# Hand-written engine orders and PSUM slots of a fused attention and Hadamard-FFN kernel, laid out anew

## The chip, the cores and the metric

The kernel runs on one core of a Trainium2 chip. That core has five engines that run side by side, each with its own instruction stream: TensorE (PE) for matmuls, VectorE (DVE), ScalarE (ACT), GpSimd (POOL), and SyncE (SP), which here only issues DMAs. They meet by semaphores. The metric is the device time of one execution in microseconds. The kernel before takes 1901.56 us (median of three runs, 1901.25 to 1902.65).

## The reference

Input x is 8 sequences of 512 tokens of width 512. Each goes through attention with compressed keys and values and rotary parts (16 heads of width 32), and then through an FFN in which fast Walsh-Hadamard transforms stand ahead of the up and down projections, each as a "sandwich" of layer norms:

```python
x = x + layernorm(attn(layernorm(x)))
x = x + layernorm(ffn(layernorm(x)))

# attn: c_kv, c_q = x @ W_dkv + b, x @ W_dq + b          (width 128)
#       k = rotary(x @ W_kr + b),  v = c_kv @ W_uv + b,  q = rotary(c_q @ W_qr + b)
#       softmax(q k / sqrt(32)) v, then @ W_o + b
# ffn:  x = fwht(x * SU_ug) / 64
#       up, gate = x @ W_up.T * scale, x @ W_gate.T * scale   (width 2048)
#       x = fwht(silu(gate) * up * SU_dp) / 64
#       x @ W_down.T * scale
```

## The kernel before

Every product is made of fp16 halves: a number is split into an upper and a lower fp16 part, and three of the four products of parts are summed in PSUM. Splitting is a large share of what the other engines do: ACT writes the upper part, DVE or POOL the lower. The Hadamard transforms are folded into the weights once, at the start, so the FFN of a batch is only `gate`, `up` and `down` matmuls.

The work of a batch is cut into small steps, and each engine has its own list of steps, written out by hand as text. There are three lists for each engine: `FRONT` (weight preparation, the attention of batch 0 and the first part of batch 1), `ORDER` (one cycle, run six times, in which the attention of batch b lies beside the FFN of the batch before and, at its end, the start of the next attention) and `BACK` (the rest). A token such as `gate.7@-1` means step `gate` number 7 of batch b - 1. `run` (in the listing below) walks the three lists and calls for each token the small function of that name in the engine's block, which waits for its semaphores and issues its instructions. So the text alone sets the order on each engine; there is no scheduler.

PSUM has eight banks. Banks 0 to 2 rotate among the attention's steps: the sets `MIDDLE` and `UPPER` put a step into bank 1 or 2, all others go into bank 0. From the order of PE's list the tables `CYCLE`, `FRONT_PRED` and `BACK_PRED` derive which step used a bank last, and so whose reader must have finished. Banks 5 and 6 hold `gate` and `up`, in pairs that DVE's `gelu` step reads, and `gate.29` waits for `gelu.27`.

Steps that are named below, with the lines of the engine functions:

- Weights: SP reads a chunk of a weight for its maxima (`ldx`, L662) and again for the split (`raw`, L675). DVE takes maxima (`mx`, L1241), `wput` and `wget` (L679, L683) carry them through memory so that all partitions see them, DVE makes the scales (`dsc`, L1396). ACT scales a chunk and writes its upper half (`cut`, L1082 and L1090), POOL its lower half (`cut`, L1577, four instructions). PE's `dy` (L828, 32 matmuls) and `dz` (L840) mix W_down, DVE finishes the lower halves (`dyl` L1420, `dzl` L1425), SP stores the result (`dst`, L688).
- Attention: PE projects (`proj`, L921 and L929), DVE multiplies by the rotary table (`proj`, L1485), POOL adds (`proj`, L1596), ACT and POOL write the halves (`tk` L1170, `tok` L1601), SP turns them into k and q with a transposing DMA (`stk`, `stq`: `stack`, L745). `smax` (L939) makes scores for the maxima (DVE L1494), `st` (L950) the scores for the exponentials (ACT `exp` L1179, `exq` L1185, `exr` L1190; lower halves `low` on POOL L1608 and DVE L1509), `av` (L961, L964) the weighted sum, `v` (L908; ACT L1159) the values.
- The next batch's x: SP loads (`xl`, L710), POOL writes the lower half of the normalized tile (`xn`, L1590).
- FFN: `gate` and `up` (L1003, 12 matmuls each), ACT `tanh` (L1210), DVE `gelu` (L1540, L1542), `hid` (ACT L1215, POOL L1636), `down` (L1028, 6 matmuls).
- `warm` (L787) are matmuls without a result that PE runs where it would wait.

Step numbers: `smax.2.0` is group 2 of the heads, score 0. `cut.0` to `cut.3` are the four chunks of W_down.

Of the kernel before, what the change touches and what calls it, by code (L numbers as in the profile page):

```python
# [66 lines left out]
        up.11@-1 st.30 st.31 proj.3.1 down.9@-1 av.3.0 st.32 st.33 gate.12@-1 up.12@-1 st.34 gate.13@-1 av.3.1
        st.35 up.13@-1 down.10@-1 st.36 down.11@-1 st.37 st.38 gate.14@-1 up.14@-1 st.39 smax.3.0 av.4.0
        smax.3.1 smax.3.2 smax.3.3 down.12@-1 gate.15@-1 smax.3.4 smax.3.5 c.1@1 smax.3.6 st.40 up.15@-1 av.4.1
        st.41 c.0@1 proj.0.0@1 smax.3.7 smax.3.8 gate.16@-1 up.16@-1 st.42 smax.3.9 smax.3.10 down.13@-1  # L70
        smax.3.11 down.14@-1 smax.3.12 smax.3.13 gate.17@-1 smax.3.14 st.43 smax.3.15 up.17@-1 st.44 st.45
        proj.0.1@1 down.15@-1 gate.18@-1 st.46 st.47 up.18@-1 av.5.0 gate.19@-1 st.48 st.49 av.5.1 st.50
        up.19@-1 proj.1.0@1 gate.20@-1 up.20@-1 smax.0.0@1 smax.0.1@1 down.16@-1 smax.0.2@1 down.17@-1
        smax.0.3@1 st.51 smax.0.4@1 down.18@-1 down.19@-1 st.52 st.53 smax.0.5@1 gate.21@-1 st.54 up.21@-1 st.55
        st.56 av.6.0 gate.22@-1 smax.0.6@1 av.6.1 st.57 up.22@-1 gate.23@-1 smax.0.7@1 down.20@-1 smax.0.8@1
        up.23@-1 smax.0.9@1 smax.0.10@1 down.21@-1 st.58 smax.0.11@1 gate.24@-1 st.59 st.60 up.24@-1 gate.25@-1
        st.61 st.62 up.25@-1 down.22@-1 st.63 proj.1.1@1 av.7.0 smax.0.12@1 gate.26@-1 smax.0.13@1 smax.0.14@1
        up.26@-1 smax.0.15@1 down.23@-1 av.7.1 v.0@1 v.1@1 v.2@1 gate.27@-1 down.24@-1 v.3@1 up.27@-1 down.25@-1
        st.0@1 st.1@1 gate.28@-1 up.28@-1 st.2@1 st.3@1 gate.29@-1 o.0 st.4@1 up.29@-1 smax.1.0@1 down.26@-1
        gate.30@-1 smax.1.1@1 st.5@1 o.1 smax.1.2@1 down.27@-1 up.30@-1 smax.1.3@1 gate.31@-1 smax.1.4@1  # L80
        up.31@-1 st.6@1 st.7@1 o.2 av.0.0@1 proj.2.0@1 smax.1.5@1 down.28@-1 down.29@-1 smax.1.6@1 smax.1.7@1
# [6 lines left out]
        hid.4@-1 exp.16 exr.8 exp.17 exq.8 exp.18 exr.9 tanh.5@-1 exp.19 exq.9 exp.20 exr.10 yn.2@-1 tanh.6@-1
        exp.21 exq.10 xn.0@1 hid.5@-1 hid.6@-1 tanh.7@-1 exp.22 exp.23 hid.7@-1 exr.11 exq.11 tanh.8@-1 exp.24
        exp.25 exq.12 xn.1@1 norm.1 exr.12 tk.3.0 hid.8@-1 tanh.9@-1 exp.26 exp.27 exq.13 exp.28 hid.9@-1 exr.13  # L90
        exr.14 tanh.10@-1 exp.29 exq.14 xn.2@1 exp.30 exp.31 exr.15 norm.2 exq.15 tanh.11@-1 exp.32 hid.10@-1
        exp.33 exr.16 hid.11@-1 tk.3.1 exq.16 xn.3@1 tanh.12@-1 exp.34 exp.35 exq.17 exr.17 yl.1@-1 tanh.13@-1
        hid.12@-1 exp.36 exr.18 exp.37 exq.18 exp.38 exr.19 exp.39 exq.19 yn.3@-1 norm.3 tanh.14@-1 c.1@1 exp.40
        hid.13@-1 hid.14@-1 exr.20 c.0@1 tanh.15@-1 exp.41 exq.20 norm.4 exp.42 exr.21 tk.0.0@1 tanh.16@-1
        hid.15@-1 exp.43 exq.21 exp.44 exp.45 exq.22 exr.22 tanh.17@-1 exp.46 exp.47 exq.23 exr.23 tk.0.1@1
        exp.48 exp.49 exq.24 hid.16@-1 hid.17@-1 exp.50 tanh.18@-1 exr.24 exr.25 fe.0@-1 tanh.19@-1 fe.1@-1
        hid.18@-1 norm.5 hid.19@-1 tanh.20@-1 exp.51 tk.1.0@1 exq.25 exp.52 exr.26 exp.53 exq.26 exp.54
        hid.20@-1 exp.55 exq.27 exr.27 exp.56 tanh.21@-1 exr.28 exp.57 exq.28 hid.21@-1 tanh.22@-1 tanh.23@-1
        exp.58 exr.29 hid.22@-1 hid.23@-1 exp.59 exq.29 tanh.24@-1 exp.60 norm.6 exr.30 exp.61 exq.30 exp.62
        tanh.25@-1 exp.63 exq.31 hid.24@-1 exr.31 hid.25@-1 v.0@1 v.1@1 v.2@1 tanh.26@-1 v.3@1 tanh.27@-1  # L100
        tk.1.1@1 hid.26@-1 norm.7 fo.0@-1 exp.0@1 exp.1@1 exq.0@1 exr.0@1 exp.2@1 exp.3@1 exr.1@1 hid.27@-1
        tanh.28@-1 exq.1@1 exp.4@1 exr.2@1 tanh.29@-1 oe.0 exp.5@1 hid.28@-1 exq.2@1 oe.1 exp.6@1 hid.29@-1
# [5 lines left out]
        smax.1.15 mtok.1 norm.0 yn.2@-1 gelu.3@-1 gelu.4@-1 low.6 low.7 xs.0@1 xs.1@1 ys.3@-1 low.8 gelu.5@-1
        low.9 low.10 xn.0@1 smax.2.0 smax.2.1 gelu.6@-1 smax.2.2 smax.2.3 smax.2.4 gelu.7@-1 smax.2.5 smax.2.6
        smax.2.7 smax.2.8 smax.2.9 smax.2.10 xn.1@1 norm.1 xs.2@1 low.11 proj.3.0 gelu.8@-1 smax.2.11 smax.2.12  # L110
        low.12 smax.2.13 smax.2.14 gelu.9@-1 smax.2.15 xs.3@1 mtok.2 low.13 low.14 xn.2@1 norm.2 proj.3.1
        gelu.10@-1 gelu.11@-1 low.15 yn.3@-1 xn.3@1 low.16 gelu.12@-1 low.17 norm.3 low.18 smax.3.0 low.19
        gelu.13@-1 smax.3.1 smax.3.2 smax.3.3 smax.3.4 gelu.14@-1 smax.3.5 smax.3.6 c.1@1 low.20 norm.4 c.0@1
        smax.3.7 smax.3.8 proj.0.0@1 gelu.15@-1 smax.3.9 smax.3.10 low.21 smax.3.11 smax.3.12 smax.3.13
        smax.3.14 smax.3.15 gelu.16@-1 mtok.3 proj.0.1@1 gelu.17@-1 fs.0@-1 low.22 fs.1@-1 low.23 fe.0@-1
# [1569 lines left out]
```

## Time and profile before

| | us |
|---|---|
| median of three runs (1901.25 to 1902.65) | 1901.56 |
| the profiled execution | 1900.29 |
| its span on the core | 1898.5 |
| PE busy in the span | 1831.3 (96%) |
| DVE, ACT, POOL busy | 1253.2, 1136.6, 944.0 |
| mean granted clock of TensorE | 0.994 |

The profiled execution takes 1.8 us more than its span, which lie outside the recorded instructions. Five lists of busy time tell little by themselves here, as the stages differ: the start, where weights are split and mixed beside the first attention, and the body of six equal cycles. The time is read by stage: the windows first, then what ends PE's idle time in a window, then the rows of the engine that it waited for.

### The profile page before, as it was taken

The page shows a single profiled execution, that of the slowest core. Times are in us where ns is not written, and L with a number is a line of the kernel's source. Part 1 is how long each engine was busy: PE and PEld are TensorE (multiplying, and loading weights), DVE is VectorE, ACT ScalarE, POOL GpSimd, SP SyncE. Part 2 cuts the span into 40 slices and gives each one's busy share as a digit, 9 for nine tenths or more (in the row PEclk, how much of TensorE's full clock was granted, in tenths as well). Part 3 has the DMA queues.
Part 4 walks back from the last instruction along what each step waited for, and adds up shares of the span by engine and source line. Part 5 has one row for each costly group of instructions (what it writes and reads, how often), then busy time and mean ns, then how long its engine had stood idle before and what let it go on. Part 6 is the DMA issues. An engine that isn't in the chain of part 4 may idle for free.

```text
span 1898.5 us, 46307 instructions
## 1 busy us (share of the span) xinstructions
PE 1831.3 (96%) x18248; PEld 1286.3 (68%) x18248; DVE 1253.2 (66%) x2669; ACT 1136.6 (60%) x2003; POOL 944.0 (50%) x1026
## 2 busy tenths in 40 slices
...
GB/s 238 253 156 146 129 71 50 116 134 74 84 143 124 98 73 95 146 112 79 96 145 119 100 68 127 138 94 64 116 136 127 79 80 144 91 84 79 106 95 84
DMA packets 351960, 213.16 MB, mean 112 GB/s; under 512 B 284160, under 2 KB 285440, under 8 KB 350720
## 3 DMA queue, kind: packets, MB, share of 16 engines
...
## 4 chain that ended last, share of the span: by engine, by line
PE 88%; ACT 4%; POOL 2%; DVE 2%; issue 2%; DMA 2%; SPq 0%; POOLq 0%; ACTq 0%; DVEq 0%
PE ps L1003 36%; PE ps L1028 18%; PE ps L950 6%; PE ps L939 5%; PE ps L961 5%; PE ps L929 5%; PE ps L995 4%; PE ps L964 3%; PE ps L840 2%; PE ps L898 2%; POOL up_w L1577 1%; PE ps L828 1%; PE ps L908 1%; ACT p_hi L1179 1%; PE ps L921 1%
## 5 line engine op out<-in xcount | busy, mean ns | idle before, releaser
L1179 ACT ACTIVATE p_hi<-ps,exp_scale 128x512 f16<-128x512 f32 x512 | 344.3, 690 | 247.4 <-PE ps L950 247.0
L1494 DVE TENSOR_REDUCE mx<-ps 128x1 f32<-128x512 f32 x512 | 335.9, 686 | 152.3 <-PE ps L939 149.4
L1608 POOL TENSOR_TENSOR p_lo<-p,p_hi 128x512 f16<-128x512 f32 x256 | 296.5, 1158 | 274.7 <-ACT p L1185 223.8
L1003 PE MATMUL ps<-x2T,gate_w 128*128 128x256 f16 x3072 | 377.4, 273 | 0.0
L1003 PE MATMUL ps<-x2T,up_w 128*128 128x256 f16 x3072 | 377.3, 273 | 0.0
L1028 PE MATMUL ps<-room 128*128 128x512 f16 x1536 | 367.7, 379 | 0.0
L1003 PEld LDWEIGHTS ps<-x2T,gate_w 128*128 128x128 f16 x3072 | 298.4, 98 | 58.8 <-issue 4.0
L1003 PEld LDWEIGHTS ps<-x2T,up_w 128*128 128x128 f16 x3072 | 299.2, 98 | 50.2 <-issue 1.9
L1636 POOL TENSOR_TENSOR room<-room 128x256 f16<-128x256 f32 x256 | 172.2, 676 | 300.3 <-ACT room L1215 298.7
L1509 DVE TENSOR_TENSOR p_lo<-ps,p_hi 128x512 f16<-128x512 f32 x256 | 173.8, 687 | 171.3 <-ACT ps L1190 138.9
L1028 PEld LDWEIGHTS ps<-room 128*128 128x128 f16 x1536 | 148.6, 97 | 155.3 <-POOL room L1636 1.0
L1210 ACT ACTIVATE room<-ps,half_gate 128x256 f32<-128x256 f32 x256 | 121.9, 477 | 120.7 <-PE ps L1003 117.7
L1540 DVE SCALAR_TENSOR_TENSOR room<-room,ps 128x256 f32<-128x256 f32 x256 | 106.3, 415 | 129.4 <-ACT room L1210 129.0
L1215 ACT ACTIVATE room<-room 128x256 f16<-128x256 f32 x256 | 104.8, 417 | 145.1 <-PE ps L1028 117.2
L939 PE MATMUL ps<-kT,qT 96*128 96x512 f16 x512 | 171.3, 387 | 9.7 <-DMA qT<-tok 4.5
L1185 ACT ACTIVATE p<-ps,exp_scale 128x512 f32<-128x512 f32 x256 | 177.7, 694 | 1.2 <-POOL p_lo L1608 0.9
L950 PE MATMUL ps<-qT,kT 128*128 128x256 f16 x1024 | 171.6, 273 | 5.6 <-DVE mx L1494 1.8
L1190 ACT ACTIVATE ps<-ps,exp_scale 128x512 f32<-128x512 f32 x256 | 169.2, 668 | 2.1
L950 PEld LDWEIGHTS ps<-qT,kT 128*128 128x128 f16 x1024 | 93.6, 98 | 59.0 <-issue 11.3
L1581 POOL TENSOR_TENSOR rs<-ve,mhalf 128x1 f32<-128x1 f32 x128 | 69.8, 552 | 102.6 <-DVE ve L1446 93.0
L1514 DVE RECIPROCAL nsc<-ps 128x256 f32<-128x256 f32 x64 | 112.1, 1751 | 5.6 <-POOL oT L1614 3.1
L1542 DVE SCALAR_TENSOR_TENSOR room<-ps,room 128x256 f32<-128x256 f32 x256 | 108.7, 424 | 8.8
...
## 6 DMA issues: line engine op xcount, KB each, us to landing
room<-down_mid SPq DMA_DIRECT2D x256, 256.0 KB, 3.0
...
x2T<-in_W_gate SPq DMA_DIRECT2D x5, 1024.0 KB, 5.4
gate_w<-in_W_down SPq DMA_DIRECT2D x4, 1024.0 KB, 5.9
```

The source lines that it names most:

```text
L939: nc.tensor.matmul(work[k], qT[0:STACK, g % 2, t, h, :], kT[0:STACK, g % 2, :, h, :], start=True, stop=True).then_inc(sm_filled.sem, 1)
L950: mm = nc.tensor.matmul(work[k][:, hh * HALF:(hh + 1) * HALF], kT[:, g % 2, kt, 2 * j + hh, :], qT[:, g % 2, 2 * qh:2 * qh + 2, 2 * j + hh ...
L1003: mm = nc.tensor.matmul(ffn_ps[i % 2][:, half * HALF:(half + 1) * HALF], weights[:, chunks[j // 4], kt, pw, j % 4 * P:(j % 4 + 1) * P], x2 ...
L1028: mm = nc.tensor.matmul(down_ps[t], hid[:, i % 2, ph, t * P:(t + 1) * P], wr[:, i % WB, pw, :], start=j == n == 0, stop=j == NJ - 1 and n ...
L1179: nc.scalar.activation(hi_buf(b, U)[:, 2 * j:2 * j + 2, :].rearrange("p h q -> p (h q)"), work[k], ACT.Exp, scale=exp_scale[:, 0:1]).then_ ...
L1185: nc.scalar.activation(p32[:], work[k], ACT.Exp, scale=exp_scale[:, 0:1]).then_inc(p_right.sem, 1)
L1190: nc.scalar.activation(work[k], work[k], ACT.Exp, scale=exp_scale[:, 0:1]).then_inc(p_left.sem, 1)
L1210: nc.scalar.activation(act[:, i % 2, :], ffn_ps[i % 2][:, 0:HALF], ACT.Tanh, scale=half_gate[:, 0:1]).then_inc(tanh_done.sem, 1)
L1494: nc.vector.tensor_reduce(mx[:, t, h:h + 1], work[k], AX.X, ALU.max).then_inc(sm_freed.sem, 1)
L1509: nc.vector.tensor_tensor(lo, work[k], hi, ALU.subtract).then_inc(st_freed.sem, 1)
L1608: nc.gpsimd.tensor_tensor(lo, p32[:], hi, ALU.subtract).then_inc(p_low.sem, 1)
L1636: nc.gpsimd.tensor_tensor(hid[:, i % 2, 1, :], act[:, i % 2, :], hid[:, i % 2, 0, :], ALU.subtract).then_inc(h_lo.sem, 1)
```

## The change

The tables `ORDER`, `FRONT` and `BACK` of all five engines, and `MIDDLE` and `UPPER`, are written anew. The functions that issue instructions, the buffers, the semaphores and the waits inside each function are the same; the file is two lines shorter, so a line of a function stands two lines higher after. The diff is table text throughout:

```diff
 ORDER = dict(
     PE="""
-        st.13 gate.4@-1 st.14 up.4@-1 st.15 down.1@-1 av.1.0 gate.5@-1 down.2@-1 st.16 st.17 av.1.1 st.18
...
+        gate.7@-1 smax.2.0 smax.2.1 up.7@-1 smax.2.2 smax.2.3 smax.2.4 down.4@-1 down.5@-1 smax.2.5 smax.2.6
...
```

In numbers of steps a cycle is what it was (PE 258, ACT 235, DVE 186, POOL 120, SP 67). It now begins at `gate.7` instead of `st.13`, so PE's `FRONT` grows from 341 to 361 steps and `BACK` shrinks from 286 to 266, and the six cycles lie later by these 20 steps. Inside the cycle neighbours have changed places. One step of the cycle has another PSUM bank. On ACT, for one, `tanh.27` stood right behind `v.3` and ahead of `tk.1.1`, and now stands behind `exp.0`, `tk.1.1`, `exp.1` and `exr.0`; on PE `gate.29` follows `st.2` instead of `st.3`. In `FRONT` steps of all engines have moved. ACT's `tk.2.1` stood behind `exp.16` and `exp.17` and now stands ahead of both; DVE's bias rows (`arow`) stand ahead of `c.1` instead of behind it. Three places in `FRONT`, on POOL and SP:

POOL in the start, where the lower halves of the attention weights (`att_w`), the rotation sums (`ra`), the halves of k and q (`tok`) and the lower halves of W_down (`up_w`, eight instructions are two chunks) follow each other. Before:

```order
L1571 TENSOR_TENSOR att_w<-gate_w,att_w 128x512
L1596 TENSOR_TENSOR ra<-ra,rb 128x512
L1577 TENSOR_TENSOR up_w<-gate_w,up_w 128x512 x8
L1601 TENSOR_TENSOR tok<-ra,tok 128x16x32
L1577 TENSOR_TENSOR up_w<-gate_w,up_w 128x512 x8
L1596 TENSOR_TENSOR ra<-ra,rb 128x512
L1581 TENSOR_TENSOR rs<-ve,mhalf 128x1
L1608 TENSOR_TENSOR p_lo<-p,p_hi 128x512
L1590 TENSOR_TENSOR nhl<-xa,nhl 128x512
```

After:

```order
L1569 TENSOR_TENSOR att_w<-gate_w,att_w 128x512
L1575 TENSOR_TENSOR up_w<-gate_w,up_w 128x512 x8
L1594 TENSOR_TENSOR ra<-ra,rb 128x512
L1575 TENSOR_TENSOR up_w<-gate_w,up_w 128x512 x8
L1599 TENSOR_TENSOR tok<-ra,tok 128x16x32
L1588 TENSOR_TENSOR nhl<-xa,nhl 128x512
L1594 TENSOR_TENSOR ra<-ra,rb 128x512
L1606 TENSOR_TENSOR p_lo<-p,p_hi 128x512
L1599 TENSOR_TENSOR tok<-ra,tok 128x16x32
```

The first two chunks have moved ahead of the rotation sum of group 1, the other two ahead of `tok`, and the `xn` of the next batch (`nhl`) ahead of the first `p_lo`.

SP in the start, from the read of W_down's first chunk (`gate_w`) to the first stack of q, with the reads of weights for their maxima (`oT`, `x2T`) and the maxima through memory (`max_mid`). Before:

```order
L675 DMA gate_w<-in_W_down 128x2048
L662 DMA oT<-in_W_up 128x4x512
L679 DMA max_mid<-room 128x3
L710 DMA xa<-in_x 128x512
L683 DMA ot<-max_mid 128x384
L675 DMA gate_w<-in_W_down 128x2048
L745 DMA_TRANSPOSE kT<-tok 128x16x128
L710 DMA xa<-in_x 128x512
L745 DMA_TRANSPOSE qT<-tok 128x16x128
```

After:

```order
L708 DMA xa<-in_x 128x512
L673 DMA gate_w<-in_W_down 128x2048
L677 DMA max_mid<-room 128x3
L673 DMA gate_w<-in_W_down 128x2048
L681 DMA ot<-max_mid 128x384
L743 DMA_TRANSPOSE kT<-tok 128x16x128
L708 DMA xa<-in_x 128x512
L660 DMA oT<-in_W_up 128x4x512
L743 DMA_TRANSPOSE qT<-tok 128x16x128
```

The read of W_up's first chunk for its maxima (`oT<-in_W_up`) has moved from the second row to just ahead of the stack of q. The second chunk of W_down (`gate_w`) stands ahead of the read of the maxima instead of behind it. The load of the next batch's first x tile (`xa`) has moved to the front.

SP later in the start, from the first stores of the mixed W_down (`down_mid`) to the third group's stacks of k and q. Before:

```order
L679 DMA max_mid<-room 128x4
L688 DMA down_mid<-room 128x1024 x2
L683 DMA yn<-max_mid 128x512
L688 DMA down_mid<-room 128x1024 x2
L745 DMA_TRANSPOSE qT<-tok 128x16x128
L723 DMA_TRANSPOSE xT<-nhl 128x8x128
L688 DMA down_mid<-room 128x1024
L745 DMA_TRANSPOSE kT<-tok 128x16x128
L745 DMA_TRANSPOSE qT<-tok 128x16x128
L710 DMA xa<-in_x 128x512
```

After:

```order
L677 DMA max_mid<-room 128x4
L686 DMA down_mid<-room 128x1024 x4
L681 DMA yn<-max_mid 128x512
L743 DMA_TRANSPOSE qT<-tok 128x16x128
L721 DMA_TRANSPOSE xT<-nhl 128x8x128
L743 DMA_TRANSPOSE kT<-tok 128x16x128
L743 DMA_TRANSPOSE qT<-tok 128x16x128
L686 DMA down_mid<-room 128x1024
L721 DMA_TRANSPOSE xT<-nhl 128x8x128
```

The fifth store stood between the transposed x tile (`xT`) and the stacks of k and q, and now stands behind both.

## Rows read from the trace of the kernel before

**Rows 1.** The page, busy time of each engine, share of the span, instructions.

```profile
PE 1831.3 (96%) x18248; PEld 1286.3 (68%) x18248; DVE 1253.2 (66%) x2669; ACT 1136.6 (60%) x2003; POOL 944.0 (50%) x1026
```

**Rows 2.** Windows: stretch, length; busy PE, PEld, DVE, ACT, POOL; clock, DMA share, GB/s.

```profile
27.00:82.00 55.00, 44.22 (x233) 19.73 (x232) 45.41 (x101) 40.38 (x45) 35.70 (x32) 0.88 0.88 255
82.00:140.00 58.00, 50.95 (x664) 37.73 (x663) 52.67 (x99) 34.23 (x58) 21.07 (x20) 0.97 0.64 181
140.00:180.00 40.00, 37.48 (x450) 25.46 (x448) 33.64 (x64) 35.40 (x50) 21.19 (x20) 1.00 0.58 133
180.00:300.00 120.00, 109.44 (x1101) 61.84 (x1100) 75.32 (x128) 118.08 (x169) 65.29 (x61) 1.00 0.42 100
300.00:1889.00 1589.00, 1588.86 (x15811) 1141.39 (x15808) 1025.33 (x2222) 903.27 (x1676) 789.43 (x877) 1.00 0.44 104
```

**Rows 3.** Chain of waits, long pieces of the body: start us, us, what.

```profile
542.14 3.93 PE ps L1003 x36
...
1583.84 3.93 PE ps L1003 x36
```

**Rows 4.** Chain of waits, 66 to 88 us.

```profile
66.26 8.92 POOL up_w L1577 x8
...
76.28 8.92 POOL up_w L1577 x8
...
85.25 3.22 PE ps L828 x32
```

**Rows 5.** Timeline of ACT and POOL: start us, us, instruction [idle before, releaser].

```profile
63.47 1.91 ACT L1090 ACTIVATE up_w<-gate_w 128x2048 f16<-128x2048 f32 x1
...
64.98 1.27 POOL L1596 TENSOR_TENSOR ra<-ra,rb 128x512 f32<-128x512 f32 x1 [1.43 <-DVE rb L1485]
```

**Rows 6.** Timeline of SP and PE; DMA issues, KB each, median us to landing.

```profile
62.53 2.77 SPq L745 DMA_TRANSPOSE qT<-tok  x1
...
68.33 0.73 PE L939 MATMUL ps<-kT,qT 96*128 96x512 f16 x2 [2.41 <-DMA qT<-tok]
...
oT<-in_W_up SPq DMA_DIRECT2D x2, 1024.0 KB, 8.4
```

**Rows 7.** Chain of waits, 95 to 108 us, and one row of SP's timeline ahead.

```profile
95.41 0.37 SPq L662 DMA_DIRECT2D x2T<-in_W_gate  x1
...
96.81 1.17 POOL nhl L1590
...
98.52 2.98 SPq L745
...
101.68 6.03 DMA qT<-tok
```

**Rows 8.** Chain of waits, 145 to 154 us, and PE's timeline at its end.

```profile
145.84 0.33 SPq L688
...
149.31 4.69 DMA qT<-tok
...
154.13 0.38 PE L939 MATMUL ps<-kT,qT 96*128 96x512 f16 x1 [1.29 <-DMA qT<-tok]
```

**Rows 9.** Timeline of ACT, DVE and PE around gate.29 in the fourth cycle.

```profile
1126.32 0.47 ACT L1210 ACTIVATE room<-ps,half_gate 128x256 f32<-128x256 f32 x1 [0.71 <-PE ps L1003]
...
1126.69 1.05 ACT L1170 ACTIVATE tok<-ra 128x1024 f16<-128x1024 f32 x1
...
1128.25 1.25 ACT L1179 ACTIVATE p_hi<-ps,exp_scale 128x512 f16<-128x512 f32 x2
...
1127.28 0.42 DVE L1542 SCALAR_TENSOR_TENSOR room<-ps,room 128x256 f32<-128x256 f32 x1
...
1126.12 1.46 PE L1028 MATMUL ps<-room 128*128 128x512 f16 x6
...
1127.85 1.47 PE L1003 MATMUL ps<-x2T,gate_w 128*128 128x256 f16 x12
...
1130.91 1.36 PE L1003 MATMUL ps<-x2T,gate_w 128*128 128x256 f16 x11
```

More of the change, by code:

```diff
@@ L67 @@
[L67 to L81, printed above, removed]
@@ L85 @@
+        down.28@-1 smax.1.5@1 down.29@-1 smax.1.6@1 smax.1.7@1 o.3 smax.1.8@1 down.30@-1 smax.1.9@1 smax.1.10@1
+        av.0.1@1 down.31@-1 st.8@1 gate.0 up.0 smax.1.11@1 st.9@1 gate.1 up.1 st.10@1 smax.1.12@1 gate.2
+        proj.2.1@1 up.2 st.11@1 gate.3 smax.1.13@1 up.3 smax.1.14@1 smax.1.15@1 down.0 st.12@1 down.1 st.13@1
+        st.14@1 gate.4 up.4 down.2 st.15@1 gate.5 av.1.0@1 st.16@1 st.17@1 up.5 av.1.1@1 st.18@1 gate.6 st.19@1
+        st.20@1 up.6 down.3 st.21@1
     """,
     ACT="""
-        exp.13 exq.6 tanh.3@-1 exr.6 hid.2@-1 exp.14 norm.0 exp.15 tanh.4@-1 exr.7 hid.3@-1 yl.0@-1 exq.7 tk.2.1
@@ L88 @@
[L88 to L102, printed above, removed]
@@ L106 @@
+        exp.16@1 hid.3 exr.8@1 exp.17@1 exq.8@1 exp.18@1 tanh.5 exr.9@1 exp.19@1
     """,
     DVE="""
[L108 to L115, printed above, removed]
-        fe.1@-1 norm.5 gelu.18@-1 proj.1.0@1 low.24 low.25 smax.0.0@1 gelu.19@-1 smax.0.1@1 smax.0.2@1
@@ L190 @@
+        gate.2 smax.1.10@1 smax.1.11@1 smax.1.12@1 up.2 proj.2.1@1 st.10@1 st.11@1 gate.3 up.3 smax.1.13@1
+        smax.1.14@1 gate.4 smax.1.15@1 down.0 st.12@1 st.13@1 st.14@1 down.1 up.4 st.15@1 down.2 gate.5 av.1.0@1
+        st.16@1 st.17@1 up.5 av.1.1@1 st.18@1 gate.6 st.19@1 st.20@1 up.6 down.3 st.21@1
     """,
     ACT="""
-        xn.0 xn.1 xn.2 xn.3 ash.0 ash.1 ash.2 ash.3 ash.4 ash.5 arh c.1 ash.6 ash.7 c.0 brh ash.8 ash.9 tk.0.0
-        ash.10 ash.11 tk.0.1 cut.0 cut.1 v.0 tk.1.0 cut.2 cut.3 v.1 v.2 dyh.0 v.3 dyh.1 tk.1.1 exp.0 exp.1 exq.0
```

426 lines of the change are left out of this document (229 added, 197 removed), and 7 rows, old and new, of the table MIDDLE.

## Prediction

> **What bounds the kernel now.** I read the shares of the page first, then windows, then the chain of waits where the windows show holes, then single rows at the places that the change touches. The page gives TensorE 96% of the span, DVE 66%, ACT 60% [rows 1]. The windows say where the rest is: from 300 to 1889 us PE is busy 1588.86 of 1589.00, while nothing else comes near (DVE 1025, ACT 903, POOL 789) [rows 2]. Before that it is idle 10.78 of 55 us (27 to 82), 7.05 of 58 (82 to 140), 2.52 of 40 (140 to 180) and 10.56 of 120 (180 to 300), together 30.9 us [rows 2]. Who holds it there changes: from 82 to 140 DVE is busy 52.67 of 58, from 180 to 300 ACT is busy 118.08 of 120 [rows 2]. Two rows of the chain fix the steady part: the same three matmul groups (36 instructions, 3.93 us) stand at 542.14 and, five cycles later, at 1583.84, so one cycle is (1583.84 - 542.14) / 5 = 208.34 us [rows 3]. So the kernel is a start-up of some 300 us that several engines limit in turn, and a body and tail that PE limits without a hole.
>
> **The body, part one of the change.** Operations and counts are the same, the cycle is only cut at another step (gate.7 instead of st.13), with neighbours swapped. PE has no idle time there that an order could remove [rows 2], so I take 0 for all six cycles and for the tail. A gain is excluded unless matmuls themselves run closer; a loss isn't, since each swap can put a reader behind a later writer and is then paid six times. That is a rival below, with its price.
>
> **The start, part two.** Four moves count; the rest trade neighbours on engines that wait anyway, and I cost them at nothing (the work that hides them is the next wait in the chain).
>
> (a) *POOL's weight splits, 66 to 85 us.* Before, the chain runs through POOL: rotation sum of proj.1.0 (64.98, 1.27 us [rows 5]), cut.0 and cut.1 (66.26, 8.92), tok.1.0 in the 1.1 us between, cut.2 and cut.3 (76.28, 8.92), and PE's dy.0 at 85.25 [rows 4]. After, cut.0 and cut.1 stand ahead of proj.1.0, and tok.1.0 stands behind cut.3. cut.0 can't begin before ACT has made its upper half, 63.47 + 1.91 = 65.38 [rows 5]. Then 65.38 + 8.92 + 1.27 + 8.92 = 84.5 instead of 85.2: 0.7 us earlier. If ACT's cut.0 comes earlier too, POOL can take it from 64.98 - 1.43 = 63.55 on, where it falls idle [rows 5]: 82.7, or 2.5 us. I take 1.5, between the two. dy.0 itself reads 3.22 us for 32 matmuls [rows 4]; the granted clock falls to the lower of its two levels, 1.2 GHz, around there (mean 0.88 from 27 to 82 [rows 2]). I leave that as it is.
>
> (b) *The first scores, 61 to 70 us.* SP's read of the first W_up chunk moves from behind raw.0 to just ahead of the stack of q. Before, the q stack is issued at 62.53 and PE's smax.0.0 follows at 68.33 after 2.41 us of waiting for it [rows 6]. After, a megabyte whose reads took 8.4 us to land (median of two [rows 6]) is issued in front, and DVE's mx.4, which reads it, stands ahead of the maxima of smax.0.*. Against that: what stands in front of that stack on DVE and POOL (the constants' rows ahead of c.1, proj.0.0 ahead of c.0) is written earlier, by up to the 2.41 us that PE waits. Bounds: 2 us earlier to 3 us later. I take 0. The Trainium skill, page "DMA: Bandwidth & Descriptors", section "Queues, rings and completion order", states that on each SDMA engine descriptors of one issuing engine's row are consumed in ring order. By that the q stack and the reads of the maxima would pay for the megabytes now ahead of them, and this move alone would be the 3 us later; the sum here doesn't use it.
>
> (c) *The second stack, 95 to 108 us.* Before, POOL splits xn.0 of the next batch behind low.0 (96.81, 1.17), so SP's x load waits until that split ends at 98.0, the k stack goes at 98.52 (2.98 us of issue), the q stack at 101.68, and its landing, 6.03 us, releases smax.1.0 [rows 7]. After, that split runs before proj.1.1, so the load and the k stack no longer wait for it. The k stack then follows SP's weight reads (the last of them before is issued at 95.41, 0.37 us [rows 7]), 95.9 + 3.0 = 98.9 for the q stack: 101.68 - 98.9 = 2.8 us earlier. Upper bound: tok.1.1 in the place of that split, so ready at 98.0, 3.7 us. Lower bound 0, where (b) comes 3 us late. DVE is then the next thing late (52.67 of 58). I take 2.6.
>
> (d) *The third stack, 145 to 154 us.* Before, a store of the mixed W_down (L688) waits for DVE and is issued at 145.84; the k and q stacks stand behind it, the q stack at 149.31 with 4.69 us to land [rows 8], and PE's smax.2.0 starts at 154.13 after 1.29 us of waiting [rows 8]. After, both stacks stand ahead of that store, and ACT's tk.2.1 stands two exponentials earlier. The q stack then waits only for POOL's tok.2.1. Bounds: 0, where tok.2.1 is as late as the stack now, and 149.31 - 145.84 = 3.5, where the q stack goes in the store's place. What it can give is taken up by ACT, idle 4.6 of 40 us here [rows 2]. I take 1.4, nearest to the 1.29 that PE waited.
>
> **The sum.** (a) and (c) lie on one chain: what (a) gives up to dy.0 is not given again by (c), which starts anew from low.0 on POOL; so (a) counts nothing of its own at 108 us. Sum at 154 us: 2.6 + 1.4 = 4.0 us. From 180 to 300 ACT has 118.08 of 120 us of work [rows 2], the same work in both kernels, so what starts 4.0 us earlier ends 4.0 earlier; and behind 300 us PE carries any shift to the end unchanged. The profiled execution took 1900.29 us (span 1898.5, so 1.8 lie around it and stay); 1900.29 - 4.0 = 1896.3. The median of the three runs is 1901.56, 1.27 above the profiled one; the forecast is given beside the median: 1901.56 - 4.0 = 1897.5.
>
> **Rivals.**
> 1. *The gain is eaten in the start: about 1900.* One megabyte in front of the q stack (b), or raw.1 in front of the read that returns the weight maxima, holds smax.0.0; then low.0, tok.1.1 and the q stack of (c) shift with it, and 3.0 of the 4.0 us are gone: 1901.56 - 1.0 = 1900.5. For it: a read of that kind took 8.4 us [rows 6], and DVE's mx.4 stands right in front of the maxima. Against: the store of L688 in (d) is a separate wait, so something remains.
> 2. *More than I count: about 1893.* DVE is idle 5.3 of 58 us (82 to 140) and ACT 4.6 of 40 (140 to 180) [rows 2]. If the new order fills most of both, 5 + 3.5 = 8.5 us go: 1893. Against: the walk shows DVE's chain through stacks and maxima that no order shortens.
> 3. *The other side: a wait in the body, paid six times.* Place: gate.29 and its bank, which DVE's gelu.27 must have read (L1542). Before, ACT runs tanh.27 (1126.32, 0.47 us) ahead of tk.1.1 (1126.69, 1.05) and the exponentials [rows 9]. DVE ends gelu.27 at 1127.28 + 0.42 = 1127.7 and PE needs the bank at 1130.91: 3.2 us to spare [rows 9]. After, exp.0, tk.1.1, exp.1 and an exr stand ahead of tanh.27. Counting from the end of v.3 on PE: exp.0 can start after gate.27 and st.0, 1.31 (a third of 3.93 [rows 3]) + 0.2, and 0.2 until its result stands: 1.7; two exponentials 1.25, tk 1.05, an exr like one of them 0.63, tanh 0.47, two gelu steps 0.84: 1.7 + 1.25 + 1.05 + 0.63 + 0.47 + 0.84 = 5.9 [rows 9]. PE is at gate.29 after gate.27, up.27, gate.28, up.28 (4 x 1.31), down.25 with two st (1127.85 - 1126.12 = 1.73 [rows 9]) and one more st (0.2): 7.2. So 1.3 us are left of 3.2. If ACT comes x us later there, PE waits x - 1.3, six times. With the 4.0 of the start, it is slower than before from (x - 1.3) x 6 > 4.0, x above 2.0. At x = 3.3 (three exponentials and a tk slipped in front) it is 12 - 4 = 8 us: about 1909.6. Against: ACT is busy only 903 of 1589 us in the body [rows 2], so a queue long enough to make it 2 us late would have to be short-lived.
> 4. *The body shortens.* Weight loads are busy only 68% beside PE's 96% [rows 1]: if that 32% were room, another order would pull matmuls together. One matmul's time, 3.93 / 36 = 0.109 us [rows 3], saved on each of 64 gate and up steps would be 7 us per cycle, 42 in six: 1859. But the triples read 3.93 at both ends of the body [rows 3], and PE has no hole between. The Trainium skill, page "Perfetto Trace Analysis", section "Identifying the Most-Contended Engine", says that matmul busy share is no good measure of distance to the roof, and to judge headroom by MFU and LDWEIGHTS busy; by that rule this rival is alive. The trace here speaks against room that an order could use, as the same steps stand 208.34 us apart in every cycle.
>
> **How the numbers follow.** Chances: the forecast (gain of 3 to 6 us) 0.42, rival 1 (gain below 3, or up to 2 lost) 0.33, rival 2 0.13, rival 3 0.11, rival 4 0.01. Measurement here tells about 0.2% from no change, 3.8 us: faster means below 1897.8, slower above 1905.4. Of the forecast's 0.42 some 0.35 lies beyond 3.8, with rivals 2 and 4 that is 0.49 faster; same 0.07 + 0.33 = 0.40 and a little of rival 3 (waits under 1.3 us per cycle) 0.02, so 0.42; slower 0.09. The range: at the low end rival 2's 8.5 us at 1893, at the high end rival 1's two lost microseconds and small waits in the body, 1903.5. About 0.03 is left out below and 0.11 above.
>
> **What would show it.** (a) dy.0 at 83 to 84.5 instead of 85.25, with four cuts on POOL broken by one rotation sum only. (b) smax.0.0 within 2 us of 68.33. (c) the q stack issued near 99, smax.1.0 near 105 instead of 107.8. (d) no wait of PE at smax.2.0, which stands before 151. Then PE without a hole from about 296 on, and the same triples of gate and up at 208.34 distance. Wrong would be: a new PE wait that repeats each cycle (gate.29, named by L1542), smax.0.0 later than 70, or PE's last wait, just ahead of 300, not earlier although smax.2.0 is.

## The result and the profile after

The new kernel takes 1904.98 us (median of 15 runs, 1901.57 to 1908.75), the kernel before 1902.16 us in the same comparison (15 runs, 1899.82 to 1904.32). The ratio is 1.0014, with a 95% interval from 1.0008 to 1.0021: slower by 2.8 us in the medians, where 4.0 us less were forecast. The profiled execution took 1906.55 us with a span of 1904.8, that is 6.3 us of span more than before.

By stages, the span grew in the place where nothing was expected. The step `gate.7`, the first of the new cycle, starts at 363.39 us; in the trace of before the same step stood at 364.38. So the start ends 0.99 us earlier. From there to the same step of the seventh cycle the new kernel needs 1621.13 - 363.39 = 1257.74 us, six cycles of before are 6 x 208.34 = 1250.04: 7.70 us lost in the body. The tail gives 0.45 us back. -0.99 + 7.70 - 0.45 = 6.26 us, which is what the last matmul ends later than before.

The page of the new kernel, as in [rows 1]:

```profile
PE 1835.0 (96%) x18248; PEld 1289.1 (68%) x18248; DVE 1258.9 (66%) x2669; ACT 1141.8 (60%) x2003; POOL 945.1 (50%) x1026
```

Engines other than PE are as busy as before. The windows, as in [rows 2]:

```profile
27.00:82.00 55.00, 42.35 (x229) 19.22 (x230) 45.34 (x103) 39.67 (x44) 36.33 (x32) 0.84 0.85 240
82.00:140.00 58.00, 51.62 (x674) 38.91 (x672) 52.54 (x92) 34.82 (x58) 22.17 (x21) 0.95 0.72 196
140.00:180.00 40.00, 37.74 (x441) 24.82 (x439) 34.99 (x72) 36.18 (x54) 21.31 (x21) 1.00 0.54 109
180.00:300.00 120.00, 110.20 (x1103) 63.98 (x1101) 75.13 (x125) 117.77 (x169) 68.47 (x63) 0.99 0.45 106
300.00:1889.00 1589.00, 1583.51 (x15772) 1138.48 (x15771) 1028.78 (x2220) 906.76 (x1671) 784.17 (x871) 1.00 0.44 104
```

Up to 300 us PE is idle 12.65 + 6.38 + 2.26 + 9.80 = 31.1 us of these windows, as before (30.9). From 300 to 1889 us it is now idle 1589.00 - 1583.51 = 5.49 us, against 0.14 in [rows 2]. The list of PE's waits over that stretch has a single line (engine and line, what it waited for, us in total, times, longest):

```profile
PE ps L937 <- DMA qT<-tok: 5.5, 4, 2.0
```

Line 937 is `smax`, and the instance is `smax.2.0`, which needs both stacks of the third group. The triples of matmuls on the chain, as in [rows 3], give the length of each cycle:

```profile
391.26 3.93 PE ps L1001 x36
...
601.08 3.93 PE ps L1001 x36
...
810.58 3.93 PE ps L1001 x36
...
1020.22 3.93 PE ps L1001 x36
...
1232.36 3.93 PE ps L1001 x36
...
1440.68 3.93 PE ps L1001 x36
```

The distances are 209.82, 209.50, 209.64, 212.14 and 208.32 us where before all were 208.34. Four cycles lose 1.2 to 3.8 us. The chain of waits names what PE waits for in the first of them (start us, us, what):

```profile
561.21 0.42 SPq L699
...
561.82 4.72 SPq L743
...
566.59 0.57 SPq L699
...
567.20 0.43 SPq L699
...
567.82 6.57 DMA qT<-tok
```

PE's timeline shows the wait itself (in brackets):

```profile
574.53 0.59 PE L937 MATMUL ps<-kT,qT 96*128 96x512 f16 x2 [1.34 <-DMA qT<-tok]
```

SP sends a weight load (L699, `wl.4`), the k stack (L743, 4.72 us of issue), two more weight loads (`wl.5`, `wl.6`), and only then the q stack, which lands 6.57 us after its issue began. In the kernel before, `wl.5` and `wl.6` stood behind the q stack. The timeline of SP there, in the second of those cycles and in the same place:

```profile
769.83 4.16 SPq L745 DMA_TRANSPOSE kT<-tok  x1
774.17 1.89 SPq L745 DMA_TRANSPOSE qT<-tok  x1
776.11 5.25 SPq L701 DMA_DIRECT2D room<-down_mid  x3
```

The q stack went 4.34 us after the k stack, directly behind it, and needed 1.89 us of issue. PE never waited.

In the fourth slow cycle a second loss follows the first. Windows of two microseconds (stretch, length, then busy time of PE, PEld, DVE, ACT, POOL, the granted clock, DMA share and GB/s) show it:

```profile
1202.00:1204.00 2.00, 0.15 (x2) 0.00 (x0) 0.00 (x0) 1.21 (x3) 2.00 (x3) 1.00 0.45 128
1204.00:1206.00 2.00, 1.86 (x7) 1.02 (x8) 1.24 (x2) 0.00 (x0) 1.32 (x2) 0.54 0.00 0
1206.00:1208.00 2.00, 2.00 (x12) 1.28 (x10) 0.10 (x2) 0.26 (x1) 0.00 (x0) 0.61 0.70 230
1208.00:1210.00 2.00, 2.00 (x11) 0.93 (x10) 2.00 (x4) 0.21 (x1) 0.00 (x0) 1.00 0.08 32
```

PE's timeline of the same stretch:

```profile
1204.14 1.01 PE L937 MATMUL ps<-kT,qT 96*128 96x512 f16 x2 [1.99 <-DMA qT<-tok]
1204.95 2.75 PE L1001 MATMUL ps<-x2T,up_w 128*128 128x256 f16 x12
```

PE stands still for 1.99 us, and after that the granted clock is 0.54 and 0.61 of full speed for some 3 us, that is at its lower level of 1.2 GHz for the most part; `up.7` takes 2.75 us instead of the usual 1.47. Of the 3.80 us that this cycle loses, 2.16 are the wait and 1.64 the lower clock. (`smax.2.0` starts 2.16 us later than it would right behind `gate.7`; the last matmuls of `gate.7` cover the first 0.17 of them, so the idle time in brackets is 1.99.)

### The profile page after: what moved, and what is told of

Read it like the earlier page. It is cut to its first block, busy times and chain, and to the rows that moved or that the text cites. A ratio compares the mean times of both kernels' runs of the same rounds, so it can differ in the third digit from the quotient of the medians.

```text
span 1904.8 us, 46308 instructions
## 1 busy us (share of the span) xinstructions
PE 1835.0 (96%) x18248; PEld 1289.1 (68%) x18248; DVE 1258.9 (66%) x2669; ACT 1141.8 (60%) x2003; POOL 945.1 (50%) x1026
## 4 chain that ended last, share of the span: by engine, by line
PE 85%; ACT 4%; DMA 3%; DVE 3%; SPq 2%; issue 2%; POOL 1%; POOLq 0%; ACTq 0%; DVEq 0%
PE ps L1001 34%; PE ps L1026 17%; PE ps L937 5%; PE ps L948 5%; PE ps L927 5%; PE ps L959 5%; PE ps L993 4%; PE ps L962 3%; PE ps L838 2%; PE ps L896 2%; DMA qT<-tok 2%; SPq L743 1%; PE ps L826 1%; POOL up_w L1575 1%; PE ps L906 1%
## 5 line engine op out<-in xcount | busy, mean ns | idle before, releaser
L937 PE MATMUL ps<-kT,qT 96*128 96x512 f16 x512 | 171.0, 389 | 18.6 <-DMA qT<-tok 11.8
L948 PEld LDWEIGHTS ps<-qT,kT 128*128 128x128 f16 x1024 | 93.2, 98 | 59.5 <-issue 10.6
```

Source lines behind the costliest of these rows:

```text
L937: nc.tensor.matmul(work[k], qT[0:STACK, g % 2, t, h, :], kT[0:STACK, g % 2, :, h, :], start=True, stop=True).then_inc(sm_filled.sem, 1)
L948: mm = nc.tensor.matmul(work[k][:, hh * HALF:(hh + 1) * HALF], kT[:, g % 2, kt, 2 * j + hh, :], qT[:, g % 2, 2 * qh:2 * qh + 2, 2 * j + hh ...
```

## The experiments

**The two loads, moved back.** One step of the new kernel's `ORDER` on SP:

```diff
-        ... wl.4@-1 stk.2.0 wl.5@-1 wl.6@-1 stk.2.1 xl.2@1 wl.7@-1 ...
+        ... wl.4@-1 stk.2.0 stk.2.1 wl.5@-1 wl.6@-1 xl.2@1 wl.7@-1 ...
```

> The new kernel with one step moved in SP's cycle: the q stack stk.2.1 ahead of the two weight loads wl.5 and wl.6 (it stood behind them), as in the kernel before. Theory A (the loads hold the stack): the q stack is issued about 1.2 us earlier after the k stack and doesn't share the rings with half a megabyte; PE's wait at smax.2.0 (1.50, 1.17, 1.32 and 3.8 us in cycles two to five) is gone, all six cycles read 208.3, and the time is 5 to 7.7 us below the new kernel: 1898 to 1900, ratio to before 0.998 to 0.999. Theory B (the loads are innocent: the stack waits for tok.2.1, or PE comes too early): the waits stay, 1904 to 1905.

Measured: 1895.92 us (5 runs, 1894.91 to 1897.08), ratio to before 0.9967 [0.9955, 0.9979]. All six cycles are 208.33 us long and PE waits for nothing between 300 and 1885 us. SP and PE in the third cycle:

```profile
767.57 4.08 SPq L743 DMA_TRANSPOSE kT<-tok  x1
771.83 1.99 SPq L743 DMA_TRANSPOSE qT<-tok  x1
...
777.19 1.47 PE L1001 MATMUL ps<-x2T,gate_w 128*128 128x256 f16 x12
778.50 0.60 PE L937 MATMUL ps<-kT,qT 96*128 96x512 f16 x2
```

The q stack takes 1.99 us of issue, and `smax.2.0` follows `gate.7` after 1.31 us, without a wait. Theory A stands, and this kernel beats both others: 6.4 us below the kernel before in the same comparison, and 9.1 below the median of the new one, some 2 us lower than theory A had it. Theory B falls by the trace of the new kernel too: POOL's `tok.2.1` ends 1.5 to 2.5 us before the q stack is issued in the second to sixth cycle. Between the two profiled executions (1906.55 and 1895.92 us) lie 10.6 us, 7.8 of them in the body and 2.85 in the start: with the same `FRONT` tables `gate.7` stands at 360.54 us here and at 363.39 in the profile of the new kernel. More on that below.

**The fault alone, put into the kernel before.**

```diff
-        ... stk.2.0 stk.2.1 wl.5@-1 wl.6@-1 wl.7@-1 ...
+        ... stk.2.0 wl.5@-1 wl.6@-1 stk.2.1 wl.7@-1 ...
```

> The kernel before with the same fault put in alone: in SP's cycle wl.5 and wl.6 ahead of stk.2.1. Theory A: the q stack is issued 1.05 to 1.25 us later and lands later still; PE came to smax.2.0 about 1.2 us later in this order, which may cover it, so 0 to 1.5 us of wait in each of six cycles, 1902 to 1911. Theory B: 1902, no wait.

Measured: 1904.07 us (12 runs, 1901.97 to 1910.5), ratio 1.0013 [1.0004, 1.0022]. Three of the six cycles lose 2.08, 4.73 and 2.73 us in the profiled execution (1910.5 us, the slowest of its runs). The worst of them:

```profile
771.67 4.20 SPq L745 DMA_TRANSPOSE kT<-tok  x1
775.91 1.05 SPq L701 DMA_DIRECT2D room<-down_mid  x2
777.15 6.99 SPq L745 DMA_TRANSPOSE qT<-tok  x1
```

On the chain of waits its landing stands as one piece:

```profile
777.15 10.58 DMA qT<-tok
```

The q stack's issue alone takes 6.99 us, and it lands 10.58 us after its issue began. So two loads between the stacks are enough to make a kernel slower that had no wait before, by 1.8 us in the medians.

**One load instead of two, and the k stack ahead of everything.** Both from the new kernel:

```diff
 e5: -  stk.2.0 wl.5@-1 wl.6@-1 stk.2.1
     +  stk.2.0 wl.5@-1 stk.2.1 wl.6@-1
 e6: -  wl.4@-1 stk.2.0 wl.5@-1 wl.6@-1 stk.2.1
     +  stk.2.0 wl.4@-1 wl.5@-1 wl.6@-1 stk.2.1
```

> The new kernel with one weight load instead of two between the stacks in SP's cycle: stk.2.0, wl.5, stk.2.1, wl.6. Theory A1 (the load's issue time, about 0.5 us each, is what the q stack loses): half of the delay, PE waits 0 to 0.6 us at smax.2.0 in the middle cycles, 1896 to 1899. Theory A2 (any load just ahead of the stack on the same rings makes its landing late): waits near those of the new kernel, about 1 us in each of four or more cycles, 1900 to 1903. Without effect of the loads at all it would stay at 1905.

> The new kernel with the k stack stk.2.0 ahead of wl.4, which waits for PE's down.0, and then three weight loads between it and the q stack. Theory A (loads between k and q stack): with a third load the q stack is no earlier, and PE's waits at smax.2.0 stay or grow, 1904 to 1909. Theory C (the k stack, held by wl.4's wait for down.0, is what comes late): the waits are gone, 1896.

Measured: with one load 1899.34 us (ratio 0.9986 [0.9976, 0.9995]), waits of 0.16 and 1.42 us in two cycles; with the k stack first 1900.27 us (0.9992 [0.9982, 1.0001]), waits of 0.73, 0.80 and 1.15 us in three. One load costs less than two, and theory C falls: an early k stack doesn't help as long as loads stand between it and the q stack. Theory A missed in the other direction, though, since three loads cost less than two had (the k stack's issue took 3.0 to 3.5 us here instead of 3.9 to 4.9, so the q stack was no later). For the single load neither A1 nor A2 fits alone: behind it the stack needed 6.0 to 6.5 us to land in four of five cycles, as A2 has it, but came early enough in most of them that PE waited in two only.

Putting the q stacks of these kernels side by side tells a late start of the stack from a long way to its landing. Lead is the time from the start of the q stack's issue to the moment at which PE would come to `smax.2.0`; the landing is counted from the start of the issue too:

| kernel, second to sixth `smax.2.0` | loads between | lead, us | issue of the q stack, us | to its landing, us | waits at `smax.2.0`, us |
|---|---|---|---|---|---|
| before | 0 | 7.5 to 8.8 | 1.8 to 3.9 | 4.3 to 5.9 | none |
| new with the loads moved back | 0 | 5.7 to 6.9 | 1.8 to 2.0 | 4.3 to 5.2 | none |
| one load | 1 | 5.2 to 6.6 | 2.8 to 3.0 | 4.3 to 6.5 | 0.16, 1.42 |
| new | 2 | 4.7 to 5.7 | 2.7 to 3.7 | 5.1 to 6.8 | 1.50, 1.18, 1.32, 2.16 |
| before with the loads ahead, first three | 2 | 7.4 to 8.0 | 6.2 to 7.1 | 9.8 to 10.6 | 2.09, 3.33, 2.74 |
| before with the loads ahead, other two | 2 | 6.3 to 6.5 | 3.2 to 3.6 | 5.2, 5.4 | none |
| k first | 3 | 5.9 to 6.5 | 3.2 to 3.6 | 4.8 to 7.0 | 0.73, 0.80, 1.15 |

PE waits where the landing, with 0.14 us behind it, comes after the lead is over: in the first slow cycle of the new kernel 6.57 + 0.14 - 5.21 = 1.50 us. A lead of 5.7 us is enough without a load in front, and 7.4 to 8.0 us can be too few with two. So it isn't only the half microsecond of issue that each load costs SP; the stack itself takes longer behind loads, by an amount that differs from cycle to cycle. Much of that is its issue: from the end of the issue to the landing it is 2.4 to 3.4 us with the loads moved back, 2.4 to 3.7 in the new kernel, and no more than 3.6 where the issue took 7 us. Why the issue took 6.2 to 7.1 us in three cycles of one kernel and 3.2 to 3.6 in two others isn't shown. The new kernel had both against it: its lead is also shorter than that of before.

**The start: what each move is worth.** The next kernels all stand on the one with the loads moved back (1895.92 us, the base from here on), so that the body is the same (single waits of 0.2 to 0.4 us stand in it in three of them). A warning on their traces first. Four of the kernels above have the same `FRONT`, and `gate.7` stands in them at 360.19 (one load), 360.54 (the base), 362.59 (k first) and 363.39 us (new). So the same start differs by up to 3 us between executions, and a difference of one or two microseconds between two traces is no verdict. Nor is one of less than a microsecond between medians: e9 to e12 were timed beside a median of 1901.59 us for the kernel before, the base beside 1902.30. The first two are attempts to get more out of the second stack:

```diff
 e3: -  SP: stq.0 ldx.8 ldx.9 xl.2@1 stk.1.0 stk.1.1 rl.0
     +  SP: stq.0 stk.1.0 ldx.8 ldx.9 xl.2@1 stk.1.1 rl.0
 e4: +  SP: stq.0 stk.1.0 ldx.8 stk.1.1 ldx.9 xl.2@1 rl.0
     +  ACT: tk.1.1 ahead of exp.0 (it stood behind exr.1)
     +  POOL: tok.1.1 ahead of low.0 (it stood behind)
```

> As e1_stack_before_loads, and in the start SP's k stack stk.1.0 right behind stq.0, ahead of the weight reads ldx.8 and ldx.9, whose last waits for DVE until 95.1. Theory A (the k stack's place, behind the reads, held smax.1.0): its 5.4 us of issue lie before 95, the q stack goes out as soon as POOL has tok.1.1 at 100.0, and smax.1.0 stands 1 to 1.7 us earlier (106 instead of 107.64); the end 0.5 to 1.7 earlier than e1_stack_before_loads. Theory B (tok.1.1, behind ACT's tk.1.1 and four exponentials, holds it): under 0.5 us.

> As e1_stack_before_loads, and in the start the whole second stack early: SP has stk.1.0 ahead of ldx.8 and stk.1.1 ahead of ldx.9, ACT has tk.1.1 ahead of exp.0 (it stood behind exr.1), POOL has tok.1.1 ahead of low.0. Theory A (the stack holds smax.1.0 and with it the start): the q stack is issued at 95 to 97, smax.1.0 stands at 101 to 103 instead of 107.64, and of these 5 us 2 to 3 reach the end: 1895 to 1898. Theory B (DVE, busy 52.5 of 58 us between 82 and 140, is full): smax.1.0 is early but the maxima queue behind DVE's other work, and under 1 us reaches the end.

Measured: 1897.84 us (0.9975 [0.9965, 0.9985]) and 1897.8 us (0.9979 [0.9971, 0.9988]), both some 2 us above the kernel they start from, though the intervals overlap. `smax.1.0` came at 108.42 and 107.65 us, later than 104.78. Neither of the theories of these two expectations holds: something got later. The chain of e3 shows what:

```profile
86.61 2.37 SPq L743
...
89.03 7.33 DMA oT<-in_W_gate
...
96.39 0.04 DVE room L1239
```

The chain of the base in the same stretch:

```profile
89.87 2.20 DVE room L1239
...
92.09 0.37 SPq L660
...
92.50 0.51 SPq L708
...
93.19 5.48 SPq L743
...
98.86 5.79 DMA qT<-tok
```

With the k stack ahead, the weight read `ldx.8` is issued at 89.03 instead of 86.37 and lands 7.33 us later, at 96.36. DVE runs in order and its `mx.8` waits for that read, with the splits that PE's `dy` steps need behind it. The chain of e4 has the same read, issued at 89.25 with 7.32 us to land. In the base, the chain is DVE's `mx.7`, the read `ldx.9` that waits for it (92.09), the x load (92.50) and the k stack.

**Undoing the four moves of the prediction, one at a time.** Step (a), POOL's splits; the first undoes POOL's half alone, the second ACT's too:

```diff
 e7:  -  POOL: cut.0 cut.1 proj.1.0 cut.2 cut.3 tok.1.0
      +  POOL: proj.1.0 cut.0 cut.1 tok.1.0 cut.2 cut.3
 e11: as e7, and
      -  ACT: v.0 cut.2 cut.3 tk.1.0
      +  ACT: v.0 tk.1.0 cut.2 cut.3
```

> As e1_stack_before_loads, with POOL's order in the start as before: proj.1.0, cut.0, cut.1, tok.1.0, cut.2, cut.3. By the prediction's step (a): dy.0 1 to 2 us later (84 to 85 instead of 82.9), smax.1.0 hardly moved, under 1 us at the end: 1896 to 1897. Rival: dy.0 is what holds the chain up to smax.1.0, and all of it, 1.5 to 2.3 us, reaches the end: 1897.5 to 1898.3.

> As e7_undo_cuts, with ACT's half of the same order undone too: tk.1.0 ahead of cut.2 and cut.3 on ACT, so that POOL's tok.1.0 no longer waits 5.4 us for it. If the cuts' place is worth what the chain says: cut.0 at 65, dy.0 at 84 to 85 instead of 82.9, and, as e7_undo_cuts carried a late dy.0 to the end in full, 1.2 to 2.3 us at the end: 1897 to 1898.3. By the prediction's step (a) (nothing of its own): 1896.

Measured: 1903.78 us (1.001 [1.0, 1.0019]) and 1897.51 us (0.9973 [0.9963, 0.9984]). In the first, `dy.0` came at 89.68 instead of 82.92 and `gate.7` 8.7 us later; POOL's timeline gives the reason:

```profile
79.58 1.16 POOL L1599 TENSOR_TENSOR tok<-ra,tok 128x512 f16<-128x512 f32 x1 [5.36 <-ACT tok L1168]
80.70 8.93 POOL L1575 TENSOR_TENSOR up_w<-gate_w,up_w 128x512 f16<-128x512 f32 x8
```

`tok.1.0` stood ahead of `cut.2` again, but ACT's `tk.1.0`, on which it waits, still stood behind ACT's `cut.3`: 5.36 us of POOL lost. So this run says nothing on the order of before; it does say what a late `dy.0` costs: 6.8 us late there, 8.7 us late at the end of the start (of the difference some 1.6 us are the lower clock, at which the 32 matmuls of `dy.0` took 3.59 us, against 1.96 in the base). Undone on both engines, `dy.0` came 0.85 us later than in the base (83.77) and `gate.7` 1.8 us (362.32), and the median is 1.6 higher; that fits the first expectation, but lies within what the same start differs by, and `dy.0` itself took 1.4 us longer in this execution (3.35).

Step (c), POOL's split of the next batch, and step (d), the store ahead of the third stack:

```diff
 e8:  -  POOL: tok.1.0 xn.0@1 proj.1.1 low.0 tok.1.1
      +  POOL: tok.1.0 proj.1.1 low.0 xn.0@1 tok.1.1
 e9:  -  SP: ln1.0@1 stk.2.0 stk.2.1 dst.4
      +  SP: ln1.0@1 dst.4 stk.2.0 stk.2.1
```

> As e1_stack_before_loads, with POOL's split xn.0 of the next batch behind low.0 as before, so that SP's x load and with it the k stack wait for it. By the prediction's step (c): smax.1.0 2 to 3 us later (107 to 108 instead of 104.8) and the end 2 to 2.6 later: 1898 to 1898.5. Rival: the weight read ldx.9, issued at 92 to 95 behind DVE's mx.7 and ahead of the k stack, holds it anyway: under 1 us.

> As e1_stack_before_loads, with the store dst.4 of the start ahead of the stacks stk.2.0 and stk.2.1 on SP, as in the kernel before. By the prediction's step (d): the q stack is issued up to 3.5 us later, smax.2.0 about 1.4 to 2 us later than 149.5, the end 1.4 later: 1897.5. Rival: ACT, full from 180 to 300, starts no later, and under 0.5 us reaches the end.

Measured: 1896.42 us (0.9972 [0.9962, 0.9981]) and 1898.83 us (0.9984 [0.9975, 0.9994]). Without (c), `smax.1.0` moved by 0.5 us (105.29), `gate.7` by 0.8 and the median by 0.5, under 1 us as the rival said. Its reason holds in part only: the read `ldx.9` goes at 93.17 there, but the x load behind it still waits for the split until 94.48, and the k stack then needs 3.98 us of issue instead of 5.48. Without (d), the q stack is issued at 148.23 instead of 145.02, `smax.2.0` starts at 152.67 instead of 149.48, and `gate.7` at 364.93, 4.4 us later. Not all of that is the store's: `dy.0` took 3.40 us in this execution, and `smax.1.0`, ahead of the store, already came 1.1 us later (105.88). The median is 2.9 us higher, and the intervals just overlap. The timeline of SP in the base:

```profile
145.02 1.99 SPq L743 DMA_TRANSPOSE qT<-tok  x1
147.08 0.90 SPq L686 DMA_DIRECT2D down_mid<-room  x1
```

And without (d):

```profile
144.19 0.32 SPq L686 DMA_DIRECT2D down_mid<-room  x1
...
148.23 1.90 SPq L743 DMA_TRANSPOSE qT<-tok  x1
```

Step (b) and the round trip of the weight maxima:

```diff
 e12: -  SP: raw.0 wput.0 raw.1 wget.0 stk.0.0 xl.1@1 ldx.4 stk.0.1
      +  SP: raw.0 ldx.4 wput.0 raw.1 wget.0 stk.0.0 xl.1@1 stk.0.1
 e10: -  SP: raw.0 wput.0 raw.1 wget.0
      +  SP: raw.0 wput.0 wget.0 raw.1
```

> As e1_stack_before_loads, with SP's first read of W_up (ldx.4) back behind raw.0, ahead of the write of the maxima, instead of just ahead of the q stack. If the read in front delays the stack (the skill-page side of the prediction's step (b)): smax.0.0 earlier than 66.3, by up to 2 us. If the place behind raw.0 holds up the maxima instead: the scales begin later than 56.8, dy.0 later than 82.9, and the end 1 to 3 us later: 1897 to 1899.

> As e1_stack_before_loads, with SP's read of the weight maxima wget.0 ahead of raw.1's megabyte, as in the kernel before. The new order's profile had DVE waiting 1.40 us for that read (its scales began at 58.8), e1_stack_before_loads had none (56.8). If the megabyte in front is what makes the landing vary, the scales start at 56.8 here, dy.0 at 83 and the end as in e1_stack_before_loads, 1895 to 1897, with no run late. Rival: raw.1 itself comes 4 us later in this order, ACT's cut.1 waits for it, and dy.0 falls behind 84: 1897 to 1899.

Measured: 1900.32 us (0.9991 [0.9981, 1.0]) and 1898.26 us (0.9982 [0.9972, 0.9992]). With `ldx.4` back at its old place the stack took 1.84 us of issue instead of 3.45, and `smax.0.0` stood 0.6 us earlier (65.68). In the ten kernels that have the megabyte right in front of that stack and `raw.1` ahead of the maxima it stands at 65.91 to 67.14, so the megabyte costs 0.2 to 1.5 us. The time rose by 4.4 us in the median all the same, with an interval that doesn't meet the base's, though the scales (57.06) and `dy.0` (83.16) began only 0.25 us later than there, so neither half of the expectation accounts for it. The profiled execution was the fastest of the ten (1897.83) and has `gate.7` only 1.5 us later; what the others lose isn't in a trace.

With the maxima ahead of `raw.1` the scales began no earlier (56.87 against 56.80), and `dy.0` came at 85.21, but not as the rival said: ACT's `cut.1` didn't wait for `raw.1`. The chain of waits shows the q stack:

```profile
60.71 8.17 DMA qT<-tok
```

The timelines of SP and ACT show what stood ahead of it and behind it:

```profile
51.03 0.43 SPq L673 DMA_DIRECT2D gate_w<-in_W_down  x1
...
60.71 5.47 SPq L743 DMA_TRANSPOSE qT<-tok  x1
66.23 2.27 SPq L673 DMA_DIRECT2D gate_w<-in_W_down  x2
...
72.19 2.00 ACT L1080 ACTIVATE gate_w<-gate_w,room 128x2048 f32<-128x2048 f32 x1 [4.30 <-DMA gate_w<-in_W_down]
```

`raw.1` is issued at 51.03 instead of 48.89, and `ldx.4`'s megabyte, at 59.90 instead of 58.32, stands only 0.8 us ahead of the stack instead of 2.3. The stack needs 5.47 us of issue instead of 3.45 and 8.17 to land instead of 5.48, `smax.0.0` starts at 69.02 instead of 66.27, and `raw.2`, which SP can only issue behind it, keeps ACT waiting for 4.30 us.

**What stays open of the start.** Why the same `FRONT` ends at 360.2 in one execution and at 363.4 in another is settled in part. The first source is TensorE's clock at the first `dy.0`, 32 matmuls that take 1.96 us in some executions and 3.3 to 3.6 in others:

| same `FRONT` | `dy.0` starts, us | takes, us | granted clock, 82 to 86 us | `st.0` starts, us | `gate.7` starts, us |
|---|---|---|---|---|---|
| one load | 83.11 | 1.96 | 1.00 | 89.59 | 360.19 |
| base | 82.92 | 1.96 | 1.00 | 88.79 | 360.54 |
| k first | 82.89 | 3.49 | 0.50 | 90.00 | 362.59 |
| new | 84.56 | 3.58 | 0.50 | 91.75 | 363.39 |

The base and the kernel with the k stack first run the same matmuls from 74.7 us up to `dy.0`, each within 0.03 us of the other. In the one the clock is then back at its upper level, 2.4 GHz, in the other still at 1.2 GHz, and `st.0` starts 1.2 us later; `gate.7` comes 2.05 us later. What decided the clock there isn't shown, and four executions do not prove that it makes the whole difference. Of the kernels with single moves undone, e8, e9, e11 and e12 had the lower clock in their profiles, e10 the upper one, so part of what they seem to lose in the trace is not their order.

A second source is seen at DVE's scales, which need the maxima from memory (idle before in brackets). In the timeline of the new kernel:

```profile
58.83 0.69 DVE L1381 TENSOR_REDUCE room<-ot 128x3 f32<-128x384 f32 x1 [1.40 <-DMA ot<-max_mid]
```

In that of the base:

```profile
56.80 0.67 DVE L1381 TENSOR_REDUCE room<-ot 128x3 f32<-128x384 f32 x1
```

In the new kernel's profiled execution that read kept DVE waiting for 1.40 us. In the nine other kernels with the same order there the scales began between 56.7 and 57.5. The new kernel's `dy.0` came 1.6 us later than the base's and took 1.6 us longer; the two together cover the 2.96 us by which its `st.0` is late, and at `gate.7` 2.85 of them are left. How often the late landing comes in unprofiled runs of the new kernel wasn't measured.

## Why the prediction was wrong

- **The step that failed** is "The body, part one of the change": "I take 0 for all six cycles". It is +7.70 us in the trace. The reason given there, that PE has no idle time that an order could remove, holds for gains alone; a loss needs a walk through each queue's order in the cycle, and the prediction walked ACT's around `tanh.27` [rows 9] and not SP's, where two loads had come between the stacks of k and q. The place that broke was not among its rows. In the profile of the new kernel a second term missed too: the start gave 0.99 us where 4.0 were forecast. Of the 10.3 us between the forecast and the measured span the body makes 7.70 and the start 3.0, and the tail gives 0.45 back.
- **Rival 3** had the kind of mechanism, a wait in the body paid each cycle, with a chance of 0.11. Its place was wrong: `gate.29` never waits (the only line in the list of body waits is L937). Its price per cycle, 2 us at its mark, lies within the 1.2 to 3.8 measured.
- **The start, in sum,** was near in two executions of four: 4.0 us were forecast, and against the trace of before `gate.7` stands 4.2, 3.8, 1.8 and 1.0 us earlier in the four with this `FRONT`. The new kernel's own profile has the least of them. Part of that is rival 1's mechanism, the maxima read behind `raw.1`, as an event of that execution, and part is the clock at `dy.0`. That the order itself gains by `raw.1`'s place isn't shown: the kernel with the maxima first is 2.3 us slower in the median, but the intervals overlap.
- **Its terms** were not what the sum says. (a) was said to count nothing of its own; e7 shows that a `dy.0` 6.8 us late reaches the end in full. (b) was taken as 0 with `smax.0.0` at 68.3; it stands at 66.27 in the base and 67.14 in the new kernel. (c) was to give 2.6 through POOL's split; undone, that split moves `smax.1.0` by 0.5 us, and the 3.1 us by which the base has `smax.1.0` early come, by its chain, with `dy.0` and `st.0` (2.3 and 2.9 early), through DVE's `mx.7` and the read that waits for it; in the new kernel, where `st.0` was no earlier than before (91.75 against 91.67), `smax.1.0` gained 0.2. (d) was taken as 1.4 of at most 3.5; undone it moves the q stack by 3.2 us, some 1.1 of which were there ahead of the store, and the median by 2.9. So where the sum came out near, it was luck, by errors that cancel.
- **The rule of the Trainium skill**, page "DMA: Bandwidth & Descriptors", section "Queues, rings and completion order", that on each SDMA engine descriptors of one issuing engine's row are consumed in ring order, was set against step (b). The trace is in line with the rule in the body, with 5.1 to 6.8 us to landing behind two loads in the new kernel against 4.3 to 5.2 with the loads moved back, and in the start, where `raw.1` and `ldx.4` nearer to the stack went with a landing 2.7 us longer (8.17 against 5.48). The price set against step (b) was too high: the megabyte in front of the stack costs 0.2 to 1.5 us of `smax.0.0`, not 3.
- **Rival 4** found nothing: with the loads moved back all cycles are 208.33 us long, as before.
